# Tying every pair of indirect transfers to a TensorE piece, with all orders and PSUM banks placed anew

**Profiler page.** How to read it: one execution, slowest core, us unless ns; L and a number is a source line. 1 busy time by engine, 2 the same in 40 slices (tenths; PEclk the granted TensorE clock), 3 DMA queues, 4 the chain that set the end, 5 groups by cost and what they waited for, 6 DMA issues and landing times.

```text
span 503.4 us, 10257 instructions
## 1 busy us (share of the span) xinstructions
PE 417.6 (83%) x2880; PEld 358.4 (71%) x2880; DVE 317.9 (63%) x1164; ACT 294.2 (58%) x757; POOL 265.2 (53%) x267
## 2 busy tenths in 40 slices
PE   3799758999998997999999998998877998589620
PEld 2686547778997985778788997887577897469400
DVE  3979897999545168999799632395973620140533
ACT  3554357539794656777938986448457586337200
POOL 1300105700777762723777377774677577726673
PEclk9989877999799999999999999999999899669955
DMA  7790115737489999656767699889969799888622
GB/s 250 187 280 1 43 42 163 231 109 191 128 242 327 293 304 270 188 156 175 225 208 198 188 299 302 276 249 314 280 176 289 232 265 304 264 227 249 181 71 73
DMA packets 111087, 106.33 MB, mean 211 GB/s; under 512 B 10088, under 2 KB 82552, under 8 KB 110904
## 3 DMA queue, kind: packets, MB, share of 16 engines
q1 hardware_dynamic: 102408, 88.31, 60.2%
q0 software_dynamic: 8192, 16.79, 11.2%
q10 hardware_dynamic: 432, 0.58, 0.3%
HBM read 76.47 MB, written 29.17 MB: 210 GB/s over the span
## 4 chain that ended last, share of the span: by engine, by line
PE 29%; DVE 24%; POOL 14%; issue 14%; DMA 10%; SPq 5%; ACT 4%; DVEq 0%; ACTq 0%; POOLq 0%
POOL og L816 8%; PE ps_hid L626 7%; PE ps_o L637 7%; POOL x_sort L806 6%; DVE conv L1078 4%; DVE stats L825 3%; DMA og<-o_sort,slots 3%; DVE qk_sin L1030 3%; ACT xn L656 2%; DMA o_sort<-o_s 2%; PE ps_x L614 2%; SPq L427 2%; DMA xg<-x_sort 2%; DVE qk_cos L1028 2%; PE bank L506 2%
## 5 line engine op out<-in xcount | busy, mean ns | idle before, releaser
L806 POOL DMA_INDIRECT x_sort<-xn,slots x128 | 130.0, 1016 | 102.7 <-DVE slots L1017 64.9
L816 POOL DMA_INDIRECT og<-o_sort,slots x128 | 126.4, 988 | 76.7 <-issue 74.6
L755 ACT ACTIVATE hid<-ps_hid,wbuf 128x128 f32<-128x128 f32 x368 | 103.2, 377 | 43.3 <-PE ps_hid L626 31.9
L626 PE MATMUL ps_hid<-xs_t,wbuf 128*128 128x128 f32 x736 | 103.1, 291 | 6.1 <-DMA wbuf<-in_w_all 3.0
L626 PEld LDWEIGHTS ps_hid<-xs_t,wbuf 128*128 128x128 f32 x736 | 94.7, 204 | 13.2 <-issue 7.3
L637 PE MATMUL ps_o<-wbuf,hid 128*128 128x128 f32 x736 | 99.1, 283 | 2.1 <-ACT hid L755 1.8
L637 PEld LDWEIGHTS ps_o<-wbuf,hid 128*128 128x128 f32 x736 | 91.2, 197 | 8.2 <-ACT hid L755 4.0
L1129 DVE SCALAR_TENSOR_TENSOR u<-og,gate,bank 128x128 f32<-128x128 f32 x64 | 19.9, 343 | 96.0 <-PE bank L606 62.7
L745 ACT ACTIVATE xs_t<-ps_x,mod 128x512 f32<-128x512 f32 (+1 forms) x48 | 37.5, 782 | 34.9 <-PE ps_x L614 33.9
L1078 DVE SCALAR_TENSOR_TENSOR conv<-v_t,lepe_f,conv 128x1024 f32<-128x1024 f32 x32 | 40.8, 1276 | 0.1
L763 ACT ACTIVATE o_s<-ps_o 128x512 f32<-128x512 f32 (+1 forms) x48 | 28.0, 583 | 19.6 <-PE ps_o L637 17.0
(11 more groups left out here) (135 smaller groups left out, 672.6 us busy)
## 6 DMA issues: line engine op xcount, KB each, us to landing
wbuf<-in_w_all SPq DMA_DIRECT2D x184, 257.0 KB, 3.6
xg<-x_sort SPq DMA_DIRECT2D x40, 256.0 KB, 5.5
o_sort<-o_s SPq DMA_DIRECT2D x40, 256.0 KB
xs<-in_x SPq DMA_DIRECT2D x16, 256.0 KB, 3.9
out<-y SPq DMA_DIRECT2D x16, 256.0 KB
x_sort<-u SPq DMA_DIRECT2D x15, 256.0 KB, 3.9
x_sort<-xn,slots POOLq DMA_INDIRECT x128
og<-o_sort,slots POOLq DMA_INDIRECT x128, 4.1
```

What stands on the lines that cost most here:

```text
L626: last = pe.matmul(ps_hid[k % 2][:, m % 2, h, :], wbuf[w % W_RING][:, h * P:(h + 1) * P], xs_t[q % XS_RING][:, t], start=True, stop=True)
L755: last = act.activation(hid[k % HID_RING][:, m % 2, h, :], ps_hid[k % 2][:, m % 2, h, :], ACT.Gelu, bias=w[:, 2 * HID + h:2 * HID + h + 1])
L806: pool.indirect_dma_start(x_sort[b % SORTS], bass.IndirectOffsetOnAxis(ap=at, axis=0), xn2[b % XN2][:, n, :], None).then_inc(s_scat[b % SO ...
L816: pool.indirect_dma_start(og[:, k, n, :], None, o_sort[b % 2], bass.IndirectOffsetOnAxis(ap=at, axis=0)).then_inc(s_gat[n], 16)
```

**Timings so far.**

- time, median of 3 runs: 507.85 us (505.49 to 508.45)
- time of the profiled execution: 505.17 us
- span of the profiled execution: 503.4 us
- TensorE busy: 417.6 us (83%)
- VectorE busy: 317.9 us (63%)
- ScalarE busy: 294.2 us (58%)
- GpSimd busy: 265.2 us (53%)
- chain that ended last: PE 29%, DVE 24%, POOL 14%, issue 14%, DMA 10%

**Computes.**

```python
h = _layernorm(x) * (1 + ca) + sa
x = x + ga * attn(h)            # q, k, v, gate; kv = k^T v; num / den; + conv(v); * gate; @ Wo.T
h = _layernorm(x) * (1 + cb) + sb
logits = h @ Wg + bg            # (8, 1024, 8)
probs = softmax(logits / 5.0)
vals, idx = top_k(probs, 2)     # two experts for each token
gates = mask / (sum(mask) + 1e-9)
hid = gelu(h @ W1[e] + b1[e])   # 128 -> 256
out = hid @ W2[e] + b2[e]       # 256 -> 128
x = x + gb * sum_e gates[e] * out[e]
```

**Modification.** A table `HELD_BY` names for each pair of indirect transfers one piece of TensorE (kind, entry, place), and GpSimd waits for that piece's semaphore ahead of the pair. All ranks in `AT` and all banks in `BANK` are new; the first 85 or so ranks of TensorE are nearly the old ones. No instruction that computes or moves data is added or taken away. On GpSimd, `scat` of entry 6 moves ahead of half of `gat` 3 and all of `gat` 4. The core of the diff:

```diff
     "PE": {
-        "prefix": [[49], [85], [113], [214], [238], [283], [363], [400]],
+        "prefix": [[49], [85], [115], [214], [238], [285], [334], [398]],
...
-            [436, 440, 443, 444, 445, 449]],
+            [435, 438, 441, 442, 444, 447]],
...
     "DVE": {
-        "pu": ... [810, 812, 813, 814, 820, 822, 823, 824, 825, 826, 827]],
+        "pu": ... [801, 803, 805, 807, 809, 810, 812, 820, 823, 824, 825]],
...
-        "cf": ... [746, 747, 748, 750, 815, 816, 817, 821], ...
+        "cf": ... [773, 774, 775, 779, 814, 816, 818, 822], ...
...
     "POOL": {
         "scat": [[4, 5, 6, 7, 8, 9, 10, 11], [12, 13, 14, 15, 16, 17, 18, 19], [20, 21, 22, 23, 24, 25, 26, 27], [44, 45, 46,
-            47, 48, 49, 50, 51], [52, 53, 54, 55, 56, 57, 58, 59], [64, 65, 66, 67, 68, 69, 70, 71], [89, 90, 91, 92, 93, 94,
-            95, 96], [100, 101, 102, 103, 104, 105, 106, 107]],
-        "gat": [[28, 29, 30, 31, 32, 33, 34, 35], [36, 37, 38, 39, 40, 41, 42, 43], [60, 61, 62, 63, 72, 73, 74, 75], [76,
-            77, 78, 79, 80, 81, 82, 83], [84, 85, 86, 87, 88, 97, 98, 99], [108, 109, 110, 111, 112, 113, 114, 115], [116,
+            47, 48, 49, 50, 51], [52, 53, 54, 55, 56, 57, 58, 59], [62, 63, 64, 65, 66, 67, 68, 69], [80, 81, 82, 83, 84, 85,
+            86, 87], [100, 101, 102, 103, 104, 105, 106, 107]],
+        "gat": [[28, 29, 30, 31, 32, 33, 34, 35], [36, 37, 38, 39, 40, 41, 42, 43], [60, 61, 70, 71, 72, 73, 74, 75], [76,
+            77, 78, 79, 88, 89, 90, 91], [92, 93, 94, 95, 96, 97, 98, 99], [108, 109, 110, 111, 112, 113, 114, 115], [116,
             117, 118, 119, 120, 121, 122, 123], [124, 125, 126, 127, 128, 129, 130, 131]],
     },
...
+HELD_BY = {
+    "scat": [
...
+        [("qk", 7, 1), ("qk", 7, 2), ("l1", 4, 11), ("qk", 7, 3), ("qT", 7, 1), ("vT", 7, 1), ("num", 7, 0), ("num", 7, 1)],
+        [("l2", 5, 9), ("l2", 5, 11), ("xsT", 6, 1), ("l2", 6, 1), ("xsT", 6, 2), ("l1", 6, 4), ("l2", 6, 4), ("l1", 6, 6)],
+    ],
+    "gat": [
...
+        [("l2", 5, 2), ("l1", 5, 5), ("b2", 3, 1), ("l1", 5, 6), ("x1T", 7, 1), ("b2", 4, 0), ("l2", 5, 6), ("l1", 5, 8)],
+        [("l2", 6, 6), ("l1", 6, 9), ("l2", 6, 9), ("l1", 6, 11), ("l2", 6, 11), ("b2", 5, 0), ("xsT", 7, 2), ("l1", 7, 2)],
+        [("l1", 7, 4), ("l2", 7, 2), ("l1", 7, 6), ("l2", 7, 5), ("l2", 7, 6), ("l2", 7, 8), ("l1", 7, 11), ("l2", 7, 11)],
+        [("l2", 7, 11), ("b2", 6, 1), ("b2", 6, 1), ("b2", 6, 1), ("b2", 6, 1), ("b2", 7, 0), ("b2", 7, 0), ("b2", 7, 0)],
+    ],
+}
...
+            def wait_for_tensor(kind, b, n):
+
+                s_done, parts = {"xT": (s_xT, CH), "qk": (s_qkp, J // 2), "vv": (s_vv, CH), "vT": (s_vT, CH), "kv": (s_kv, 1),
+                                 "qT": (s_qT, CH), "den": (s_den, 1), "num": (s_nm, CH), "rT": (s_rT, CH),
+                                 "gate": (s_gate, CH), "out": (s_out, CH), "x1T": (s_x1T, CH), "logit": (s_lg, 1),
+                                 "prefix": (s_pos, 1), "gT": (s_gT, 1), "b2": (s_b2, CH), "xsT": (s_xsT, QUADS),
+                                 "l1": (s_l1, COUPLES), "l2": (s_l2, COUPLES)}[kind]
+                pool.wait_ge(s_done, parts * b + n + 1)
+
             def stage(kind, b, n):
+                if kind in HELD_BY:
+                    wait_for_tensor(*HELD_BY[kind][b][n])
                 if kind == "pow1":
```

More of the change, by code:

```diff
@@ L39 @@
     "PE": {
[7 rows of a table removed]
[L47 to L51, removed]
@@ L52 @@
-        "x1T": [[43, 45], [60, 61], [102, 103], [192, 194], [211, 215], [270, 271], [347, 352], [391, 392]],
-        "logit": [[46], [67], [107], [197], [222], [276], [355], [393]],
-        "prefix": [[49], [85], [113], [214], [238], [283], [363], [400]],
-        "gT": [[73], [177], [178], [229], [362], [374], [388], [402]],
-        "xsT": [[82, 88, 95, 105, 115, 120], [132, 137, 143, 149, 156, 163], [176, 183, 201, 217, 227, 240], [253, 256, 259,
[6 rows of a table removed]
[7 rows of a table added]
+        "num": [[15, 16], [33, 34], [68, 69], [100, 101], [181, 182], [232, 233], [276, 277], [358, 359]],
@@ new lines @@
+        "den": [[21], [35], [70], [107], [184], [235], [280], [360]],
+        "rT": [[27, 28], [40, 41], [75, 76], [122, 128], [188, 189], [241, 242], [291, 292], [366, 370]],
+        "gate": [[29, 32], [38, 39], [71, 72], [157, 169], [187, 190], [236, 237], [293, 305], [363, 364]],
+        "out": [[36, 37], [42, 44], [80, 81], [164, 173], [195, 196], [247, 248], [300, 310], [372, 375]],
+        "x1T": [[43, 45], [60, 61], [103, 104], [193, 194], [211, 215], [268, 271], [320, 323], [385, 387]],
@@ L63 @@
+        "logit": [[46], [67], [108], [197], [224], [273], [328], [391]],
+        "prefix": [[49], [85], [115], [214], [238], [285], [334], [398]],
+        "gT": [[73], [177], [178], [229], [357], [388], [389], [404]],
+        "xsT": [[82, 89, 96, 105, 113, 121], [133, 138, 144, 150, 156, 163], [176, 183, 201, 217, 227, 243], [254, 258, 262,
[6 rows of a table added]
             450, 451, 454, 456, 458, 461, 463, 465]],
[4 rows of a table removed]
[4 rows of a table added]
             455, 457, 459, 460, 462, 464, 467, 468]],
[1 row of a table removed]
[1 row of a table added]
     },
     "ACT": {
-        "app1": [[0, 1], [5, 14], [36, 37], [45, 54], [90, 91], [155, 156], [188, 189], [229, 230]],
@@ L73 @@
[L73 to L76, removed]
[10 rows of a table removed]
-        "gelu": [[69, 70, 75, 76, 81, 86, 92, 94, 99, 100, 106, 107], [111, 112, 116, 117, 119, 121, 124, 126, 128, 130, 133,
[3 rows of a table removed]
+        "app1": [[0, 1], [5, 14], [36, 37], [45, 54], [87, 97], [155, 156], [184, 190], [225, 226]],
@@ new lines @@
+        "h1": [[2, 3], [9, 18], [38, 39], [51, 57], [90, 100], [157, 158], [188, 194], [232, 233]],
+        "vev": [[4, 6], [17, 20], [41, 42], [56, 64], [95, 103], [160, 162], [197, 198], [259, 260]],
+        "vt": [[7, 10], [19, 24], [46, 48], [66, 68], [136, 139], [172, 175], [200, 217], [278, 281]],
+        "tap": [[8, 11], [25, 26], [47, 49], [67, 73], [137, 140], [173, 178], [201, 218], [280, 282]],
[10 rows of a table added]
+        "gelu": [[69, 70, 75, 76, 82, 85, 89, 93, 98, 101, 106, 107], [111, 112, 116, 117, 121, 122, 124, 126, 128, 130, 133,
[3 rows of a table added]
@@ L91 @@
             357, 358, 360, 361, 363, 364, 366]],
-        "oev": [[74, 85, 93, 97, 104, 109], [115, 120, 125, 129, 132, 135], [159, 169, 176, 184, 206, 218], [224, 231, 236,
-            241, 245, 249], [253, 257, 264, 266, 270, 274], [286, 297, 301, 309, 315, 320], [324, 328, 332, 336, 340, 350],
+        "oev": [[74, 79, 92, 99, 105, 109], [115, 120, 125, 129, 132, 135], [159, 169, 176, 185, 204, 215], [220, 228, 235,
+            238, 243, 247], [250, 255, 268, 271, 274, 276], [293, 297, 303, 310, 316, 320], [324, 328, 332, 336, 340, 350],
@@ L96 @@
     "DVE": {
[7 rows of a table removed]
-        "kvm": [[18], [38], [158], [240], [345], [492], [570], [717]],
-        "conv": [[19, 21, 23, 25], [39, 41, 42, 43], [150, 152, 154, 156], [226, 230, 234, 237], [348, 350, 354, 363], [476,
[10 rows of a table removed]
[7 rows of a table added]
+        "kvm": [[18], [38], [158], [240], [345], [494], [586], [709]],
+        "conv": [[19, 21, 23, 25], [39, 41, 42, 43], [150, 152, 154, 156], [224, 228, 232, 236], [348, 350, 354, 363], [481,
[10 rows of a table added]
         "nw1": [[], [], [68, 70, 72, 74, 76, 78, 80, 82, 85, 88, 91, 94], [109, 114, 118, 120, 121, 122, 123, 124, 126, 128,
             130, 132], [248, 249, 250, 251, 252, 253, 254, 255, 256, 257, 258, 259], [361, 364, 366, 368, 370, 371, 372, 374,
[6 rows of a table removed]
[6 rows of a table added]
         "ch": [[84, 87, 90, 93, 96, 100, 104, 106, 108, 110, 111, 112, 113, 116], [163, 165, 167, 169, 170, 171, 172, 173,
             174, 175, 176, 178, 181, 183], [262, 263, 264, 265, 266, 267, 268, 269, 270, 271, 272, 273, 274, 276], [396, 398,
[19 rows of a table removed]
[19 rows of a table added]
             888]],
[2 rows of a table removed]
[2 rows of a table added]
             838, 839, 845, 846, 847, 849], [856, 857, 858, 859, 865, 866, 867, 869], [875, 876, 877, 879, 885, 886, 887,
             889]],
[2 rows of a table removed]
[2 rows of a table added]
     },
@@ L164 @@
     "SP": {
-        "load": [[0, 1], [2, 3], [7, 8], [9, 10], [30, 31], [90, 98], [109, 110], [137, 138]],
+        "load": [[0, 1], [2, 3], [7, 8], [9, 10], [30, 31], [90, 99], [109, 110], [135, 136]],
         "zero": [[4], [5], [6]],
[11 rows of a table removed]
-        "ost": [[35, 43, 47, 50, 54, 60], [69, 75, 81, 87, 92, 97], [115, 118, 126, 131, 144, 149], [152, 159, 163, 168, 172,
-            177], [190, 191, 197, 202, 207, 212], [221, 230, 236, 243, 249, 256], [260, 265, 269, 287, 293, 294], [298, 302,
[11 rows of a table added]
+        "ost": [[35, 41, 47, 52, 58, 62], [70, 75, 82, 88, 93, 97], [115, 118, 121, 131, 146, 148], [151, 156, 163, 166, 172,
```

(25 more changed lines are left out.)

**Outcome.** Change in run time: +1.3%.

| kernel | median | runs | ratio to the kernel before, 95% interval |
|---|---|---|---|
| before | 505.28 us | 42 | |
| changed | 509.04 us (503.86 to 515.04) | 42 | 1.0128 [1.0105, 1.0151] |

The change made the kernel slower. The ratio is of the runs within 1.5% of each kernel's own fastest, 34 of the changed kernel and 19 of the one before, so it lies above the quotient of the two medians, 1.0074, and that of the means of all runs, 1.0083.

A forecast was written before the change was run, and what follows sets the result against it. Bound where TensorE runs out of sorted tokens because the last scatter comes late, the gain capped by GpSimd at 12 us; 507.85 less 9 gives 499 us, range 487 to 511, with 0.53 for faster, 0.27 within 1%, 0.20 slower.

The forecast's parts named there:

- The 16 us: TensorE at 425 to 450 us: 69 matmuls worth some 9 us, so about 16 us lost for want of sorted tokens.
- the term that won 8 to 9 us: GpSimd behind the last scatter: 8 to 9 of at most 12 us won, twelve pairs standing between the last two scatters.
- The other side: Holds pass TensorE lateness to GpSimd; gathers 4 and last slots late, last scatter some 8 us later: 516 us; slower 0.20.
- the start unchanged: Start of the kernel: nearly the old order, so its time was to stay.

**Why the prediction was wrong.**

**Main cause.** The new order puts the choice of experts of entry 7 on VectorE behind four sums of entry 4, and moves the gather that these sums wait for some 20 us later. The choice starts at 393.7 us though its logits are ready at 387.7, and TensorE stands for 4.1 us in front of the prefix count that follows it; the chain that ended last runs through this wait. With the choice and the slots of entry 7 moved ahead of those sums, and every hold kept, the ratio to the kernel before fell from 1.0128 [1.0105, 1.0151] to 0.9997 [0.9957, 1.0037]. By the ratio that is the whole loss; by the medians 2.6 us of some 4 are left, so its exact share is open.

**What was right.** The kernel before loses TensorE time at 425 to 450 us for want of sorted rows, and the change does close part of that hole: 121 matmuls at clock 1.00 in place of 69 at 0.71, with TensorE idle for 6.8 us in place of 8.7. The 16 us that the prediction counted as lost there were too many as idle time: TensorE was busy for 16.3 of these 25 us, and the rest was slower work. But the hole closed because TensorE came later. The experts of entry 6 began at 405.6 us, not 399.9, and the last tile's work at 435.7 us, not 431.3.

**The step that failed** is the term that won 8 to 9 us. In the kernel before, GpSimd was idle for 12.3 us behind the last scatter (the transfers that write the sorted tokens of entry 7), 10.0 us in front of gather 6 and 2.3 in front of gather 7. The prediction counted 8 to 9 of these as won, because twelve pairs of gathers now stand between the last two scatters, and it had the last scatter start no later. None were won: in the changed kernel the idle time behind the last scatter is again 12.3 us (1.6 within gather 5, 10.7 in front of gather 6), and the scatter starts 2.5 us later, at 406.3 us instead of 403.8.

The prediction took the twelve pairs for room and did not follow them. They need 12 times 2.5 us, 30 us. Scatter 6 ended at 367.4 us, gather 4 at 398.7 (398.5 before). Moving a scatter ahead of gathers on a queue that runs without a gap moves the gathers back by as much: nine pairs were moved behind this scatter (not twelve, as the prediction has it; three stood there before). Before, the first four pairs of gather 4 had gone out by 366.8 us, and their sums were done 21 us ahead of the choice; now they go out at 378 to 388 us and their sums stand in its way. So GpSimd's idle time in front of the last scatter grew from 5.3 to 7.6 us. The Trainium skill, Perfetto Trace Analysis, section Sequencer Loop, says that an engine's instruction, once in its queue, waits for its semaphores; the trace agrees, with 5.0 us of VectorE idle while a ready choice stood behind.

An earlier start of the last scatter would not have been enough by itself. With the holds taken out it started at 402.2 us, ahead of the kernel before, and the kernel still took 507.15 us beside 503.90: gather 6 then waited for 12.3 us and gather 7 for 3.6.

**The other side was named, but priced too high.** The prediction's way to a slower kernel was that gather 4 comes late, the last slots behind it too, and the last scatter starts 8 us later, for 516 us. Gather 4 was late on the way and the slots behind its sums, as it says; the delay was 2.5 us and the time 509 us, and the loss ran over the prefix and TensorE, not over the scatter. It was blamed on the holds. In the two traces of the changed kernel a hold was rarely what came last: on the run of pairs from scatter 4 to gather 4 it cost 0.5 us in one and 1.7 us in the other, at the last pair of gather 2. With only the choice and slots, or only one PSUM bank, moved, the holds cost about 3 us on this run.

**The part of the holds**, GpSimd's waits for TensorE pieces, is settled only in part. With the three repairs (the choice and slots first, another bank for one transpose, stores of entry 5 behind those of the expert results) the kernel takes 502.70 us with holds, ratio 0.9977 [0.9929, 1.0025], and 502.51 without, 1.0013 [0.9969, 1.0056]: no cost can be told there. With the new orders unmended, taking the holds out gives 1.0028 [0.9985, 1.0071], against 1.0128 with them, nearly as much as the mended order gives back; by the medians, each beside the kernel before on the same chip, it is 3.3 us over the kernel before without them, and 3.8 and 4.8 us with them. So their part is between about 1 us and most of the loss, and the two causes overlap. In the traces the execution without holds is ahead by 3.9 us from scatter 1 on, where it had no half-speed stretch, and has lost this lead at the end; whether holds bring that stretch about is not shown. The prediction had the start unchanged; in the changed kernel's trace scatter 1 started 3.0 us late (129.0 against 126.0), but by the end of gather 4 next to nothing of that was left (398.7 against 398.5). They can cost a great deal: on the orders of the kernel before, holds taken from its own trace made it 1.0197 [1.0133, 1.0261]. There each pair was tied to a TensorE piece that had ended as little as 0.3 us ahead of it, and pairs that had followed each other without a wait took over delays of TensorE of up to 3 us.

**What mattered less.** TensorE's longest new wait, 5.9 us for a PSUM bank at 321 us, looked like the largest loss. With another bank it became one of 4.3 us a few pieces on, the later wait in front of the prefix grew from 4.1 to 6.5 us, and the kernel took 509.50 us.

**What to carry to other kernels.**

When a transfer is moved ahead in a queue that is never idle, price what moves back, and look for whoever waits for that on an engine that takes its work in order. The longest idle time of the busiest engine need not be on the path: follow each wait to what is released by it, and see whether a later wait absorbs the gain. Here a wait of 5.9 us was removed, one of 4.3 us came in its place, and nothing was won by the median. Tying one engine's order to another's progress can cost: with holds set tight to a trace the kernel took 511.86 us beside 503.10, and with the mended order no cost could be told.

**What the runs showed of the hardware that was not expected.**

The granted clock of TensorE differs between executions of one kernel at the same place in the same work. The windows view of 90 to 110 us, for the changed kernel and for its repetition:

```profile
90.00:110.00 20.00, 18.17 (x77) 12.80 (x76) 14.76 (x52) 4.80 (x9) 6.94 (x8) 0.74 0.44 138
```

```profile
90.00:110.00 20.00, 18.24 (x114) 14.11 (x114) 19.36 (x58) 7.89 (x16) 10.33 (x9) 1.00 0.62 180
```

One ran half of this stretch at 1.2 GHz (the mean of 0.74 mixes the levels 0.5 and 1.0), the other all of it at 2.4 GHz: 77 matmuls against 114 in 20 us, with TensorE busy for 18.2 of the 20 us in both. Some 4 us hang on it at this place: from the start of scatter 0 to that of scatter 1 it took 51.7 us in the one and 47.5 in the other. At the end 1.1 us are left (spans of 506.6 and 505.5 us). The 4 us are as much as the change itself was worth, so one trace beside another is not a measurement of a change of this size. The Trainium skill, TensorE: Matmul & The Clock Gate, section What's actually happening, says that the gate's timing is not tied to the kernel's start and so varies from run to run; these two traces fit that, and don't show that it is the reason here.
